# Attention output sums by transposes and GpSimd additions, an earlier accumulator copy, and an earlier first shift transpose

## What was changed

The constant matrix is gone: TensorE transposes the accumulator's four 128-column blocks, ScalarE copies the 17 used columns of each of the four groups (272 elements a partition, where it copied 68), and GpSimd adds the groups in two operations, at the end of its step. The accumulator is copied after the sixth exponential instead of the seventh. The first shift rows are turned ahead of the seventh product of the second maxima instead of behind the last.

```diff
+        FIRST_SHIFT = 6
+        ACC_AT = 2 * QUAD - 2
...
-            sel = sb("sel", [P, HD + 1], fp32)
-            o_sum = sb("o_sum", [P, 2, TPC, HD + 1], fp32)
+            o_raw = sb("o_raw", [P, 2, TPC, GROUPS, HD + 1], fp32)
+            o_two = sb("o_two", [P, TPC, 2, HD + 1], fp32)
+            o_sum = sb("o_sum", [P, TPC, HD + 1], fp32)
...
                         pe.wait_ge(s_acc, i + 1)
                         for t in range(TPC):
-                            last = nc.tensor.matmul(p_log[:, bank, t * (HD + 1):(t + 1) * (HD + 1)],
-                                                    accT[:, i % 2, t * P:(t + 1) * P], sel[:, :], start=True, stop=True)
+                            last = nc.tensor.transpose(p_log[:, bank, t * P:(t + 1) * P], accT[:, i % 2, t * P:(t + 1) * P],
+                                                       ident)
                         last.then_inc(s_turn, 1)
...
                     for s in range(LEAD):
                         for x in range(ITEMS):
+                            if s == 1 and x == FIRST_SHIFT:
+                                pe.wait_ge(s_pick, len(SIDES))
+                                shift_rows(0, bank_of(0, -1))
                             max_part(s, x)
-                    pe.wait_ge(s_pick, len(SIDES))
-                    shift_rows(0, bank_of(0, -1))
...
                         act.wait_ge(s_turn, turned["out", i])
-                        after(act, s_norm, i - 1)
-                        nc.scalar.copy(o_sum[:, i % 2].rearrange("p t w -> p (t w)"),
-                                       p_log[:, bank, 0:TPC * (HD + 1)]).then_inc(s_oc, 1)
+                        after(act, s_osum, i - 1)
+                        nc.scalar.copy(o_raw[:, i % 2], p_log[:, bank, :].rearrange("p (t g w) -> p t g w", g=GROUPS, w=VW)[
+                            :, :, :, 0:HD + 1]).then_inc(s_oc, 1)
...
-                            if kt == 2 * QUAD - 2 and i:
-                                copy_acc(i - 1)
                             if kt == SHIFT_AT - 1 and i < STEPS - 1:
                                 copy_shift(i + 1, bank_of(i, POS_SHIFT))
+                            if kt == ACC_AT - 1 and i:
+                                copy_acc(i - 1)
...
                     def reciprocal(i):
-                        dve.wait_ge(s_oc, i + 1)
+                        dve.wait_ge(s_osum, i + 1)
                         after(dve, s_norm, i)
-                        nc.vector.reciprocal(den[:, :], o_sum[:, i % 2, :, HD]).then_inc(s_den, 1)
+                        nc.vector.reciprocal(den[:, :], o_sum[:, :, HD]).then_inc(s_den, 1)
...
+                    def group_sums(i):
+                        pool.wait_ge(s_oc, i + 1)
+                        nc.gpsimd.tensor_tensor(o_two[:], o_raw[:, i % 2, :, 0:2, :], o_raw[:, i % 2, :, 2:4, :],
+                                                ALU.add).then_inc(s_two, 1)
+                        pool.wait_ge(s_two, i + 1)
+                        nc.gpsimd.tensor_tensor(o_sum[:], o_two[:, :, 0, :], o_two[:, :, 1, :], ALU.add).then_inc(s_osum, 1)
...
                         if 0 <= i - LEAD < len(f_pieces):
                             scale_weights(i - LEAD)
+                        if i >= OUT_LAG:
+                            group_sums(i - OUT_LAG)
                     finish(STEPS - 2)
+                    group_sums(STEPS - 1)
                     finish(STEPS - 1)
```

More of the change, by code:

```diff
@@ L536, in adaln_block_kernel @@
             p_acc = ps("p_acc", [P, CH], fp32)
-            s_setup, s_pick, s_sel = sem("s_setup"), sem("s_pick"), sem("s_sel")
+            s_setup, s_pick = sem("s_setup"), sem("s_pick")
             s_win2, s_shst = ([sem(f"{n}{i}") for i in range(2)] for n in ("s_bwin", "s_shst"))
-            (s_mx, s_row, s_log, s_prob, s_mg, s_pst, s_sh, s_turn, s_shT, s_pv, s_acc, s_oc,
+            (s_mx, s_row, s_log, s_prob, s_mg, s_pst, s_sh, s_turn, s_shT, s_pv, s_acc, s_oc, s_two, s_osum,
              s_den, s_norm, s_xg, s_xup, s_fdiv, s_fexp, s_fstep, s_ft, s_ftc, s_lnbn, s_lnstep, s_lnvar,
@@ L543, in adaln_block_kernel @@
                  "s_mx", "s_row", "s_log", "s_prob", "s_mg", "s_pst", "s_sh", "s_turn", "s_shT", "s_pv", "s_acc",
-                 "s_oc", "s_den", "s_norm", "s_xg", "s_xup", "s_fdiv", "s_fexp", "s_fstep", "s_ft", "s_ftc",
+                 "s_oc", "s_two", "s_osum", "s_den", "s_norm", "s_xg", "s_xup", "s_fdiv", "s_fexp", "s_fstep", "s_ft", "s_ftc",
                  "s_lnbn", "s_lnstep", "s_lnvar", "s_lnsqrt"))
@@ L694, in _ @@
                         for x in range(ITEMS):
+                            if s == 1 and x == FIRST_SHIFT:
+                                pe.wait_ge(s_pick, len(SIDES))
+                                shift_rows(0, bank_of(0, -1))
                             max_part(s, x)
-                    pe.wait_ge(s_pick, len(SIDES))
-                    shift_rows(0, bank_of(0, -1))
                     pe.wait_ge(s_setup, 1)
-                    pe.wait_ge(s_sel, GROUPS - 1)
                     for i in range(STEPS):
@@ L823, in _ @@
                     nc.vector.memset(p_acc[:, :], 0.0).then_inc(s_setup, 1)
[L824 to L828, removed]
                     nc.vector.tensor_copy(ident_h[:], ident)
@@ L895, in finish @@
                         pool.wait_ge(s_den, i + 1)
-                        nc.gpsimd.tensor_tensor(o_n[:], o_sum[:, i % 2, :, 0:HD],
+                        nc.gpsimd.tensor_tensor(o_n[:], o_sum[:, :, 0:HD],
                                                 den[:].unsqueeze(2).broadcast_to((P, TPC, HD)), ALU.mult).then_inc(s_norm, 1)
```

## The program it belongs to

```python
# x: (4, 2048, 256), 16 heads of 16
h = _layernorm(x) * (1 + ca) + sa
k_, v_, q_ = split(einsum('bld,ed->ble', h, w_in))       # 256 each
logits = einsum('bhld,bhmd->bhlm', q, k) * 16 ** -0.5 + bias[None]
out = einsum('bhlm,bhmd->bhld', softmax(logits), v)
x = x + ga * out
h = _layernorm(x) * (1 + cb) + sb
x = x + gb * fp4_ffn(h)                                   # 256 -> 704 (gate, up) -> 256
```

## Baseline

| what | value |
|---|---|
| median of 3 runs | 620.37 us (617.85 to 636.2) |
| the profiled execution | 618.46 us |
| its span, slowest core (cores 596.7 to 616.7) | 616.7 us |
| busy TensorE / VectorE / ScalarE / GpSimd | 87% / 78% / 58% / 30% |
| attention steps | about 120 to 505 us of the span |

### Profiler output for the unedited kernel

How to read it: one execution, slowest core, us unless ns; L and a number is a source line. 1 busy time by engine, 2 the same in 40 slices (tenths; PEclk the granted TensorE clock), 3 DMA queues, 4 the chain that set the end, 5 groups by cost and what they waited for, 6 DMA issues and landing times. The chain is left out here.

```text
span 616.7 us, 19161 instructions; the slowest of 8 cores (596.7 to 616.7 us)
## 1 busy us (share of the span) xinstructions
PE 537.7 (87%) x7970; PEld 238.3 (39%) x7970; DVE 480.8 (78%) x1377; ACT 355.5 (58%) x718; POOL 186.8 (30%) x365
## 2 busy tenths in 40 slices
PE   2867958699999989999999999999999970879996
PEld 2635731223333333334334334334333420345554
DVE  7574288687788869998999988998998325789983
ACT  5393320177677757787787877887887661212220
POOL 3133110112244536556567431231231112021100
PEclk9896875578888979999999999999999995879996
DMA  8621339200533606416425325415511000000000
GB/s 250 203 103 67 124 104 225 62 3 10 135 77 67 138 4 142 103 42 141 102 43 141 90 55 141 109 36 140 127 24 48 2 2 1 0 0 19 18 16 19
DMA packets 22615, 48.27 MB, mean 78 GB/s; under 512 B 4736, under 2 KB 14208, under 8 KB 22528
## 3 DMA queue, kind: packets, MB, share of 16 engines
q1 hardware_dynamic: 20480, 46.90, 30.3%
q0 software_dynamic: 2048, 0.15, 0.3%
HBM read 40.92 MB, written 5.96 MB: 76 GB/s over the span
## 5 line engine op out<-in xcount | busy, mean ns | idle before, releaser
L785 DVE CUSTOM_DVE_ANT_0 part_out<-p_max,sum_tab 128x512 bf16<-128x512 f32 x512 | 325.0, 687 | 51.0 <-PE p_max L622 50.7
L761 ACT ACTIVATE probs<-p_log 128x512 f32<-128x512 f32 x512 | 269.9, 607 | 97.4 <-PE p_log L640 97.1
L622 PE MATMUL p_max<-k_st,q_st 48*32 48x512 f16 x2048 | 196.6, 411 | 9.8 <-DMA q_st<-q_scr 9.2
L631 PE MATMUL p_log<-q_st,k_st 50*32 50x512 f16 x2048 | 165.4, 396 | 8.0 <-DMA q_st<-shiftT 6.1
L640 PE MATMUL p_log<-bias_win,pick 64*32 64x512 f16 x2048 | 164.3, 394 | 0.1
L652 PE MATMUL p_acc<-probs,v_st 128*17 128x512 f32 x1024 | 140.7, 620 | 5.0 <-ACT accT L743 4.2
L631 PEld LDWEIGHTS p_log<-q_st,k_st 50*32 50x32 f16 x2048 | 45.0, 93 | 132.7 <-ACT probs L761 101.8
L622 PEld LDWEIGHTS p_max<-k_st,q_st 48*32 48x32 f16 x2048 | 52.9, 93 | 63.1 <-DVE part_max L785 37.3
L876 POOL DMA_DIRECT2D q_st<-shiftT x64 | 37.1, 580 | 89.1 <-ACT shiftT L754 89.0
L640 PEld LDWEIGHTS p_log<-bias_win,pick 64*32 64x32 f16 x2048 | 53.0, 95 | 24.8 <-issue 2.2
L883 POOL TENSOR_SCALAR neg_max<-row_max 128x4 f32<-128x4 f32 x32 | 7.1, 223 | 151.0 <-DVE row_max L793 151.0
(11 more groups left out here) (116 smaller groups left out, 524.4 us busy)
## 6 DMA issues: line engine op xcount, KB each, us to landing
bias_win<-g_scr SPq DMA_DIRECT2D x64, 190.0 KB, 7.1
sum_tab<-g_scr SPq DMA_DIRECT2D x16, 736.0 KB, 5.8
k_st<-k_scr SPq DMA_DIRECT2D x32, 192.0 KB, 6.2
k_scr<-part SPq DMA_DIRECT2D x8, 384.0 KB, 3.2
q_st<-q_scr SPq DMA_DIRECT2D x32, 96.0 KB, 6.2
X<-in_x SPq DMA_DIRECT2D x4, 512.0 KB, 11.4
q_scr<-part SPq DMA_DIRECT2D x4, 384.0 KB, 2.9
f_raw<-in_w_gu SPq DMA_DIRECT2D x1, 1408.0 KB, 14.6
```

The costliest lines, as they stand in the source:

```text
L622: last = nc.tensor.matmul(p_max[lo:lo + COLS, max_slot(s, x), :], q_st[side:side + STACK, b, at + lo:at + lo + COLS], k_st[side:side + STA ...
L631: nc.tensor.matmul(p_log[lo:lo + COLS, bank_of(i, POS_LOG[kt]), :], k_st[side:side + rows, stack(i), kt * P + lo:kt * P + lo + COLS], q_st ...
L761: nc.scalar.activation(probs[:, kt, :], p_log[:, bank_of(i, POS_LOG[kt]), :], ACT.Exp).then_inc(s_prob, 1)
L785: nc.vector.tensor_tensor_reduce(out=part_out[:, max_slot(s, x), :], in0=p_max[:, max_slot(s, x), :], in1=sum_tab[:, buf(s), at:at + CH], ...
```

## A guess before measuring

The prediction took TensorE to set the pace in the attention stage, with VectorE its closest rival. Its terms, -13 - 4 - 2 + 3 + 0.6, were given as about -16 us: 604 us, 8 times in 10 between 595 and 613.

## Measured

The kernel now needs 3.6% less time.

The kernel after takes 595.93 us (median of 4 runs, 594.09 to 597.09), the kernel before, beside it, 619.11 us. The ratio is 0.9639 with a 95% interval of 0.9589 to 0.9689: 3.6% faster, 23.2 us by the medians. (The ratio counts only executions in which neither die ran slowed against the other, so it is not quite 595.93 over 619.11.) A later comparison gave 0.9643 (0.9598 to 0.9687).

The account below looks back on a forecast made before the run.

Parts of the forecast that it names:

- TensorE paces the steps: Attention stage: TensorE sets the pace, busy 49.36 of 50 us against VectorE's 47.49; a step takes about 11.4 us.
- The sums' hold falls by 0.41 us a step, 13 us in all: Head-group sums in TensorE's stream: four transposes hold it 0.59 us instead of 1.00, 13 us less in 32 steps.
- The accumulator's earlier copy removes TensorE's wait for it, 4 us: Accumulator copy in the steps: made earlier, it can remove most of TensorE's 4.2 us wait; counted as 4 us less.
- The first shift rows save only 2 us, since VectorE's next table is requested when the second maxima end and takes 4.8 us to land: Stage start: the 6.1 us transfer wait closes, but VectorE's table comes late; TensorE gains three buffered products, about 2 us.
- VectorE, almost as busy, takes 3 us back: Attention stage: VectorE, busy 47.49 of 50 us, has little room left, so 3 us of the gain are given back.
- GpSimd's additions and the wider copy hide, except 0.6 us at the end: GpSimd's two additions and ScalarE's 272-element copy hide in the steps, adding about 0.6 us net at the stage's end.
- The way to slower, shift rows late behind GpSimd's additions: In the steps: GpSimd reaches shift rows late, TensorE waits some 0.8 us a step, about 634 us; slower had chance 0.04.

Follow-up runs that it names:

- the repeated run: The kernel after, unchanged, timed again beside the kernel with doubled transposes: 597.0 us, ratio 0.9643 to the kernel before.

## Looking back

### Why the prediction was right in direction and short in size

The kernel became 3.6% faster, 595.93 against 619.11 us. The main cause is that the head-group sums hold TensorE's stream 0.58 us a step where the old products held it 1.00 (the hold is the time from their start to the start of TensorE's next operation). With only the sums changed the kernel took 0.980 of the time before (12.0 us less), and when each transpose of the kernel after was made twice, which brings the hold back to 1.02 us, 11.5 us came back. The other two parts gave 4.5 us (accumulator copy alone, ratio 0.9926) and 6.6 us (first shift rows alone, ratio 0.9891), and the single gains add up to a ratio of 0.962, where the whole change measured 0.9639.

The forecast was 604 us, 16 us less than before, with 595 to 613 as its range; the time came out at the range's fast end. (The terms as written add up to 15.4 us, 605 us.) Step by step:

- **TensorE paces the steps.** Right. It was busy 49.36 of 50 us in mid-stage before, and is busy all of 50 after.
- **The sums' hold falls by 0.41 us a step, 13 us in all.** Right. It fell by 0.42 us, and the sums alone gave 12.0 us. The size was read off four transposes of the same type that the kernel already made elsewhere in the stage.
- **The accumulator's earlier copy removes TensorE's wait for it, 4 us.** Right in mechanism, small in size. The wait fell from 4.2 us to nothing, and the copy alone gave 4.5 us. In an undisturbed step it is worth more than the listed wait: 0.23 us, 7.1 us in 31 steps.
- **The first shift rows save only 2 us, since VectorE's next table is requested when the second maxima end and takes 4.8 us to land.** Wrong, and the largest miss. The table requested there is not the next one used. Each table serves a head, that is two steps of maxima: the first two steps use head 0's, step 0 of the main loop measures head 1, whose table is among the stage's first loads, and the request in question is for head 2, two steps later. The trace after shows it: the request goes out at 114.38 us and VectorE works on the next maxima at 114.54. So nothing stood behind the gap of 6.1 us; from the first maximum to the first logits the median core now takes 18.4 us instead of 24.5, and the part alone gave 6.6 us. The term was 2 and should have been 6. The trace before held the answer too, as VectorE's wait there (5.96 us) was put down to TensorE and not to a transfer.
- **VectorE, almost as busy, takes 3 us back.** Something was taken back, about as much as forecast; that it was VectorE is likely in part and not shown. The times can't tell: sums and accumulator copy together gained 16.6 us with an interval of 13.2 to 20.0, and the terms forecast are 17 without the 3 us and 14 with it. The traces can (table below): an undisturbed step fell by 0.64 us, 19.8 us in 31 steps, and the 31 steps became only 15.3 us shorter in the median core, so 4.5 us came back in longer steps. It fits that VectorE was busy 64.62 of the 70 us from 230 to 300 us before and is busy 69.91 of them after. What lengthened the single steps stays open.
- **GpSimd's additions and the wider copy hide, except 0.6 us at the end.** Right. The additions take 0.425 and 0.308 us, and the stretch behind the last copy grew from 110.9 to 111.4 us in the median core.
- **The way to slower, shift rows late behind GpSimd's additions.** It didn't come, but in the step looked at it was near. GpSimd ends its additions at 305.70 us, while the row maxima's merge had ended at 304.97, so the rows are made up to 0.7 us later than they could be, and are ready at 306.44. TensorE turns them at 306.58, 0.14 us later; for none of the 32 turns on the slowest core does the trace name GpSimd as what TensorE waited for. The 634 us given for this way doesn't follow from its 0.8 us a step either: 32 steps of it on top of the forecast make 630, on top of the kernel before 646.

| what was changed | most frequent step at full clock | first to last copy of sums, 31 steps, median of 8 cores |
|---|---|---|
| first shift rows alone (the steps are those of before) | 11.43 us | 353.7 us |
| accumulator copy alone | 11.20 us | 350.5 us |
| sums alone | 11.03 us | 342.6 us |
| sums and accumulator copy | 10.79 us | 337.3 us |

In every row the stretch became shorter by less than 31 times what the step lost: 3.2 for 7.1 us, 11.1 for 12.4, 16.4 for 19.8.

So the 4 us missing at the start are the main part of the distance between forecast and result. In the steps two misses nearly cancel, the copy forecast at 4 us and worth 7 in undisturbed steps, and the give-back forecast at 3 and measured at 4.5: 14 us forecast net, 15.3 measured. The remaining 2 us or so are within the interval of the ratio and are not located.

TensorE's clock takes no part in the difference. The slowest cores before and after both have a mean granted clock of 0.891. From 130 to 200 us some cores were at 0.81 and some at 1.00 in both profiles, more of them at 0.81 after, and cores of the same level compare alike: the 31 steps fell from 353.1 to 337.8 us (medians) at 1.00 and from 360.6 to 344.6 at 0.81. In the series where the single changes ran, the clock from 130 to 200 us was 0.98 or more on every core of each profile and the gains had the expected sizes.

### What to carry to other kernels

When one engine is busy nearly all of a steady loop, an operation in its stream is worth about its hold, the distance from its start to that of the next one, times the number of steps; here 13 us by that rule and 12.0 measured. The listed times of its instructions, added up, are not needed and mislead, since they overlap. The idle gaps of the second busiest engine say how much more can be gained before it sets the pace: on the slowest cores VectorE idled 0.8 to 1.3 us in most undisturbed full-clock steps (0.3 us in three) before 0.64 us a step were gained, and idles 0.6 us in most and 0.01 in seven of them after. A further gain on TensorE alone would be expected to show nothing in those seven; that wasn't tested. Before a transfer is named as the next limit, work out by index which iteration uses it: a table asked for now may be needed two steps later.

### What the runs showed of the hardware

Four 128x128 float32 transposes, one instruction each, hold TensorE 0.58 us at full clock, eight 1.02 us, so one more costs 0.11 us, although each is listed at 273 ns. The Trainium skill (TensorE: Matmul & The Clock Gate, Part 4: PE-mode transpose) has about 275 ns for a bf16 transpose of that size within a kernel. The trace agrees, with 273 ns for one here in float32; in a row they overlap, and the hold is far less than the sum. The old form, four products with 17 moving columns, came as eight instructions with a full 128x128 weight load each (192 ns, the median), and held TensorE 1.00 us: it moved 136 columns where the transposes move 512, and took longer. In the trace its eight weight loads alone span 0.97 us, the four of the transposes 0.42.

The first five microseconds of step 0 ran at a granted clock of 0.50 (1.2 GHz) on the slowest core before (120 to 125 us, then 0.75) as well as after, where only the maxima products ran ahead of it. The windows (each from:to and length, busy PE, PEld, DVE, ACT, POOL, then granted clock, DMA share, GB/s), before:

```profile
120.00:125.00 5.00, 4.89 (x89) 2.67 (x97) 3.80 (x11) 3.59 (x7) 0.00 (x0) 0.50 0.00 0
125.00:130.00 5.00, 5.00 (x108) 1.51 (x96) 4.34 (x15) 3.57 (x8) 1.15 (x2) 0.75 0.03 4
```

And after:

```profile
108.00:113.00 5.00, 5.00 (x40) 0.97 (x36) 5.00 (x17) 0.00 (x0) 1.18 (x2) 0.50 0.27 56
113.00:118.00 5.00, 5.00 (x93) 1.83 (x93) 4.97 (x18) 3.55 (x7) 0.61 (x3) 0.50 0.43 82
118.00:123.00 5.00, 5.00 (x112) 1.55 (x96) 4.62 (x17) 3.84 (x10) 1.15 (x2) 0.80 0.21 73
123.00:130.00 7.00, 7.00 (x145) 2.17 (x145) 6.02 (x22) 5.24 (x11) 1.00 (x4) 0.81 0.01 2
130.00:200.00 70.00, 68.97 (x1279) 22.50 (x1269) 57.72 (x191) 50.95 (x106) 31.25 (x71) 0.81 0.35 73
```

Closing the gap moved this rise earlier with everything else and saved nothing of it.

The granted clock then stays at 0.81 up to 200 us on this core, and not on all: before, from 130 to 200 us, cores 2, 3, 6 and 7 had 0.81 and cores 0, 1, 4 and 5 had 1.00; after, six cores had it (0.80 or 0.81), and in the repeated run all eight. In the profiles of the single changes and of sums with accumulator copy no core had it in that stretch. The Trainium skill (TensorE: Matmul & The Clock Gate, Part 1) describes a peak-current limit that takes a whole die to 13/16 of the clock, 0.81. The level agrees with this trace. That it takes the whole die does not hold in the profile before, where cores 0 and 1 ran at 1.00 beside 2 and 3 of the same die. What decides which cores are held stays open.
